# Four layers of graph network: some adjacency tiles kept in SBUF between sweeps, and a ring of four split subtiles for one of eight

## The edit

Four tiles of adj_t, the last of each group (t = 15), get a place of their own in SBUF (keep). They are loaded once, in the last quarter of the first pass, and used there and in the four sweeps. For the groups 0 and 1 the tile t = 14 is kept too, in acc, which is free once the first pass's last weight product is done; these are loaded once in sweep 1. The ring of a_hi and a_lo shrinks from 8 to 4 places. The loads of tiles thus go from 384 to 362. The table place says where each subtile is read from, and last_of which subtile frees a raw buffer.

```diff
--- before.py
+++ after.py
@@ -29,8 +29,10 @@
     UNITS = NG * NG
     US = 2 * CB
     SWEEPS = 4
-    RING = 8
+    RING = 4
     S0 = UNITS * US
+    LAST_T = NB // 2 - 1
+    KEPT2 = 2
 
     ctx = ExitStack()
     with ctx:
@@ -46,6 +48,7 @@
         raw = sb("raw", [P, 4, 2 * CW])
         a_hi = sb("a_hi", [P, RING, CW], F32R)
         a_lo = sb("a_lo", [P, RING, CW], F32R)
+        keep = sb("keep", [P, NG, 2 * CW])
         acc = sb("acc", [P, NB * P])
         prod_t = sb("prod_t", [P, 2, GW])
         w_sb = sb("w_sb", [P, 5, D])
@@ -86,6 +89,7 @@
         ident_made = sem("ident_made")
         eps_made = sem("eps_made")
         tile_in = [sem(f"tile_in{i}") for i in range(4)]
+        kept_in = [sem(f"kept_in{i}") for i in range(NG + KEPT2)]
         stats0_ready = sem("stats0_ready")
         mv0_ready = sem("mv0_ready")
         std0_ready = sem("std0_ready")
@@ -124,14 +128,38 @@
             return S0 + ((sweep - 1) * NG + g) * NS + s
 
         tiles = []
+        place = {}
+        last_of = []
         for u in range(UNITS):
             c, g = u // NG, u % NG
-            tiles += [(adj_t, g, c * GB + t) for t in range(GB)] + [(adj, c, g * GB + t) for t in range(GB)]
+            for t in range(US // 2):
+                n = n_of0(u, 2 * t)
+                source = (adj_t, g, c * GB + t) if t < GB else (adj, c, g * GB + t - GB)
+                stays = t < GB and source[2] == LAST_T
+                for half in range(2):
+                    place[n + half] = (None, g, half) if stays else (len(tiles), None, half)
+                if not stays:
+                    tiles.append(source)
+                    last_of.append(n + 1)
+        S0_TILES = len(tiles)
         for sweep in range(1, SWEEPS + 1):
-            tiles += [(adj_t, g, t) for g in range(NG) for t in range(NB // 2)]
+            for g in range(NG):
+                for t in range(NB // 2):
+                    n = n_of(sweep, g, 2 * t)
+                    stays = g if t == LAST_T else NG + g if t == LAST_T - 1 and g < KEPT2 else None
+                    for half in range(2):
+                        place[n + half] = (None, stays, half) if stays is not None else (len(tiles), None, half)
+                    if stays is None:
+                        tiles.append((adj_t, g, t))
+                        last_of.append(n + 1)
+
+        def kept(i):
+            return keep[:, i, :] if i < NG else acc[:, (i - NG) * 2 * CW:(i - NG + 1) * 2 * CW]
 
         def sub_raw(n):
-            return raw[:, n // 2 % 4, n % 2 * CW:(n % 2 + 1) * CW]
+            m, i, half = place[n]
+            tile = raw[:, m % 4, :] if m is not None else kept(i)
+            return tile[:, half * CW:(half + 1) * CW]
 
         def sub(t, n):
             return t[:, n % RING, :]
@@ -211,8 +239,12 @@
             def load_tile(m):
                 source, g, t = tiles[m]
                 if m >= 4:
-                    sp.wait_ge(sub_lo, 2 * (m - 4) + 2)
+                    sp.wait_ge(sub_lo, last_of[m - 4] + 1)
                 sp.dma_start(raw[:, m % 4, :], source[g, t].rearrange("p b n -> p (b n)")).then_inc(tile_in[m % 4], 16)
+
+            def load_kept(i):
+                source = adj_t[i, LAST_T] if i < NG else adj_t[i - NG, LAST_T - 1]
+                sp.dma_start(kept(i), source.rearrange("p b n -> p (b n)")).then_inc(kept_in[i], 16)
 
             load_x(0)
             load_tile(0)
@@ -227,8 +259,17 @@
             for i, b in enumerate((b1, b2, b3)):
                 sp.dma_start(b_sb[:, i, :], b.rearrange("(a n) -> a n", a=1).to_broadcast([P, D])).then_inc(const_in, 16)
 
-            for m in range(4, len(tiles)):
+            kept_at = {place[n_of0((NG - 1) * NG + g, CB - 3)][0]: g for g in range(NG)}
+            for m in range(4, S0_TILES):
                 load_tile(m)
+                if m in kept_at:
+                    load_kept(kept_at[m])
+            for m in range(S0_TILES, len(tiles)):
+                load_tile(m)
+                for g in range(KEPT2):
+                    if last_of[m] == n_of(1, g, 2 * LAST_T - 3):
+                        sp.wait_ge(z_ready, z_row(NG - 1, 1) + 1)
+                        load_kept(NG + g)
 
             for q in range(NQ):
                 sp.wait_ge(x_upd, 2 * NQ + q + 1)
@@ -260,9 +301,11 @@
             act.activation(table_warm[:, :], eps_sb[:, :], ACT.Sqrt)
 
             def hi(n, accum=None):
-                m = n // 2
-                if n % 2 == 0:
+                m, i, half = place[n]
+                if half == 0 and m is not None:
                     act.wait_ge(tile_in[m % 4], 16 * (m // 4) + 16)
+                if half == 0 and m is None and n < n_of(2, 0, 0):
+                    act.wait_ge(kept_in[i], 16)
                 if n >= RING:
                     act.wait_ge(sub_used, n - RING + 1)
                 if accum is None:
```

## The computation

```python
h = relu(layernorm(x))
x = x + (adj / rowsum(adj)) @ h @ W_in + (adj.T / colsum(adj)) @ h @ W_out
h = relu(layernorm(x))
x1 = silu((adj @ h) @ W1 + b1)
x = x + silu((adj @ x1) @ W1 + b1)
for W, b in ((W2, b2), (W3, b3)):      # relu layers, D = diag(1/sqrt(rowsum(adj + I)))
    h = relu(layernorm(x))
    x = x + relu((D @ (adj + I) @ D) @ h @ W + b)
```

## The kernel as it stood

| | |
|---|---|
| time, median of 3 runs | 1160.04 us (1157.68 to 1160.54) |
| profiled execution | 1157.68 us, span 1155.9 us |
| PE busy | 1122.3 us (97%) |
| DVE busy | 1047.3 us (91%) |
| ACT busy | 893.3 us (77%) |
| DMA moved | 408.28 MB, mean 353 GB/s |
| mean granted TensorE clock | 0.999 of full speed |

### One profiled run, no edit

One profiled execution on the slowest core, in us unless ns is written; L12 is line 12 of the kernel. 1 busy time (PEld: TensorE's weight loads), 2 busy tenths in 40 slices (PEclk: granted clock), 3 DMA queues, 4 the chain that ended last, 5 costly groups with the idle time before them and its releaser, 6 DMA issues.

```text
span 1155.9 us, 14026 instructions
## 1 busy us (share of the span) xinstructions
PE 1122.3 (97%) x5120; PEld 918.7 (79%) x5120; DVE 1047.3 (91%) x1419; ACT 893.3 (77%) x1265; POOL 48.0 (4%) x40
## 2 busy tenths in 40 slices
PE   4999999999999899999999999999999999999997
PEld 4677888888876678888888887878887888888886
DVE  5899999989999998998987999999989999998885
ACT  6888787788778868787777778788777878777663
POOL 0000000000000000000000211201112011100000
PEclk9999999999999999999999999999999999999999
DMA  9999999999988879999999899998999999998994
GB/s 327 338 346 373 361 400 390 353 391 397 357 316 302 308 289 378 382 396 376 392 362 357 316 390 341 354 387 333 365 340 349 370 341 359 358 385 358 368 349 177
DMA packets 58244, 408.28 MB, mean 353 GB/s; under 512 B 6464, under 2 KB 7488, under 8 KB 9024
## 3 DMA queue, kind: packets, MB, share of 16 engines
q1 hardware_dynamic: 58176, 407.40, 92.4%
HBM read 405.27 MB, written 2.10 MB: 352 GB/s over the span
## 4 chain that ended last, share of the span: by engine, by line
PE 73%; DVE 18%; ACT 5%; DMA 2%; issue 2%; ACTq 0%; DVEq 0%
PE bank L605 46%; PE bank L609 23%; DVE a_lo L386 12%; PE bank L616 2%; ACT a_hi L271 2%; DMA raw<-in_adj_dram 1%; PE bank L637 1%; ACT act_raw L304 1%; DVE stats L416 1%; DVE x_sb L483 1%; ACT a_hi L269 1%; DVE h_lo L409 1%; ACT act_raw L295 1%; DMA raw<-in_adj_t_dram 1%; DVE zt L391 1%
## 5 line engine op out<-in xcount | busy, mean ns | idle before, releaser
L386 DVE TENSOR_TENSOR a_lo<-raw,a_hi 128x1024 fp32r<-128x1024 f32 x768 | 899.3, 1218 | 84.2 <-ACT a_hi L269 57.6
L269 ACT ACTIVATE a_hi<-raw 128x1024 fp32r<-128x1024 f32 x512 | 510.6, 1051 | 114.4 <-DMA raw<-in_adj_t_dram 112.9
L605 PE MATMUL bank<-a_hi,h_hi 128*128 128x512 f32 x1536 | 480.5, 394 | 15.5 <-ACT a_hi L271 15.4
L609 PE MATMUL bank<-a_lo,h_hi 128*128 128x512 f32 x1536 | 480.0, 394 | 10.5 <-DVE a_lo L386 8.9
L605 PE MATMUL bank<-a_hi,h_lo 128*128 128x512 f32 x1536 | 474.6, 390 | 0.0
L609 PEld LDWEIGHTS bank<-a_lo,h_hi 128*128 128x128 f32 x1536 | 284.3, 188 | 88.7 <-DVE a_lo L386 32.3
L605 PEld LDWEIGHTS bank<-a_hi,h_hi 128*128 128x128 f32 x1536 | 284.5, 189 | 74.1 <-DVE h_lo L409 14.6
L605 PEld LDWEIGHTS bank<-a_hi,h_lo 128*128 128x128 f32 x1536 | 288.9, 188 | 61.6
L271 ACT ACTIVATE a_hi<-raw 128x1024 fp32r<-128x1024 f32 x256 | 268.4, 1051 | 49.7 <-DMA raw<-in_adj_dram 25.1
L304 ACT ACTIVATE act_raw<-x_sb,lnbias,lnscale 128x128 f32<-128x128 f32 x96 | 39.7, 484 | 40.0 <-DVE lnbias L444 40.0
L251 POOL TENSOR_TENSOR std<-mv,eps_sb 128x4 f32<-128x4 f32 x16 | 17.4, 1087 | 936.1 <-DVE mv L420 936.1
(11 more groups left out here) (50 smaller groups left out, 183.0 us busy)
## 6 DMA issues: line engine op xcount, KB each, us to landing
raw<-in_adj_t_dram SPq DMA_DIRECT2D x320, 1024.0 KB, 6.7
raw<-in_adj_dram SPq DMA_DIRECT2D x64, 1024.0 KB, 7.0
x_sb<-in_x_dram SPq DMA_DIRECT2D x4, 512.0 KB, 11.2
out_dram<-x_sb SPq DMA_DIRECT2D x8, 256.0 KB, 6.6
w_sb<-in_L_gnn_W_dram SPq DMA_DIRECT2D x3, 64.0 KB, 12.8
b_sb<-in_L_gnn_b_dram SPq DMA_DIRECT2D x3, 64.0 KB, 10.8
w_sb<-in_L_gnn_W_in_dram SPq DMA_DIRECT2D x1, 64.0 KB, 13.7
w_sb<-in_L_gnn_W_out_dram SPq DMA_DIRECT2D x1, 64.0 KB, 13.3
```

The source lines that it names most:

```text
L269: act.activation(sub(a_hi, n), sub_raw(n), ACT.Copy).then_inc(sub_hi, 1)
L386: dve.tensor_tensor(sub(a_lo, n), sub_raw(n), sub(a_hi, n).bitcast(F32), ALU.subtract).then_inc(sub_lo, 1)
L605: pe.matmul(bank[half][:, :], weights, hi_a[:, half * GW:(half + 1) * GW], start=start and weights is hi_w, stop=False)
L609: last = pe.matmul(bank[half][:, :], hi_w, lo_a[:, half * GW:(half + 1) * GW], start=False, stop=stop)
```

## Expected

The prediction took TensorE to bound the sweeps, with DMA almost as tight. From 1160 us it took off 8.5 for saved loads and added 2.5 for the smaller ring: 1154 us, range 1144 to 1165.

## Timing with the edit

New time over old: 1.0084, so slower.

The changed kernel takes 1170.02 us (1168.65 to 1171.25, 4 runs) against 1160.29 us before: a ratio of 1.0084, 95% interval 1.0058 to 1.0109, or 9.7 us slower. It moved 385.21 MB instead of 408.28 MB. So the 22 loads are gone, and the kernel is slower all the same. The profiled executions are single ones: before, 1157.68 us (span 1155.9 us), the fastest of its four; after, 1169.13 us (span 1167.3 us). Their spans are 11.4 us apart, the medians 9.7 us.

What follows compares the result with a forecast made beforehand.

Steps and rivals of the forecast that it cites:

- the price of the ring: In the sweeps, the smaller ring caps the lead at four subtiles and costs 1 to 4 us.
- the strongest way to a slower kernel: Ring binds in eight layer norm groups and sixteen first-pass units, about 1 us each: about 1170 us; chance of slower 0.20.
- The other half of that way: In the first pass's sixteen units, TensorE waits about 1 us more in each, with DMA idle meanwhile.
- The saved loads: In the sweeps, 22 fewer loads save 60 us of transfer, nearly all hidden behind TensorE; 7 to 10 us come back.
- The sum 1160 - 8.5 + 2.5: Whole kernel: time before, less the gain from saved loads, plus the smaller ring's cost, gives 1154 us.
- 16 us that TensorE was said to lose: Sweeps, 480 to 1100 us: of 620 us, what 579 us of subtiles and some 25 us of small products leave.
- TensorE does set the pace in the sweeps: In the four sweeps TensorE bounds the kernel at 1.36 us a subtile, with DMA almost as tight beside it.
- The stretch from 340 to 440 us: DVE-bound part of the first pass, VectorE busy for 96.47 us and DMA at 0.85; it gains nothing.

## Review

### Why the prediction was wrong

**The main cause.** The shorter ring made the kernel slower, and it did so alone: with the ring cut from 8 places to 4 and every load left in, the kernel took 1169.34 us against 1160.86 (ratio 1.0085), as slow as the whole change (1170.02 against 1160.29, ratio 1.0084). ACT and VectorE can then finish less work ahead of TensorE, and where VectorE has layer norm work between the subtiles, TensorE has to wait for a_lo: the eight groups with such work took 387.69 us after and 377.14 us before, 10.5 of the 11.4 us between the two profiled executions.

**The step that failed: the price of the ring.** The prediction gave it 1 to 4 us; it was 9.9 us (6.6 to 13.0; the medians are 8.5 us apart). Its argument was that ACT is stopped at each group's start anyway, as it copies the previous product after its fourth subtile and must wait for TensorE to finish that group. This is true of the fourth subtile only. Behind it, in the kernel before, ACT did three subtiles without a wait (from 677.75 us) and VectorE three without a gap (from 680.58 us), and so VectorE entered the layer norm work ahead. With four places ACT must wait for a place again and again: 114.2 us in all between 480 and 1100 us, against 0.8 us before. That wait of 0.8 us was read as "the ring does not bind, so half will do". It said that 8 places are enough; it said nothing about 4.

The size can be estimated from rows. A place is taken when ACT starts on it and free when TensorE has used it. Four places are 4 x 1.36 = 5.4 us of TensorE's time; ACT's 1.06 us and VectorE's 1.23 us go off, and at most 3.2 us of finished work can lie ahead of TensorE. In a layer norm group VectorE has two lots of extra work, each 0.68 + 0.68 + 0.88 + 0.38 + 0.78 (five small operations) + 0.68 = 4.1 us, within some 17 subtiles, in which it gains only 17 x (1.36 - 1.14) = 3.7 us; 1.14 us is one of eleven in a row that took 12.57 us. It thus needs a lead of 8.2 - 3.7 = 4.5 us. With 3.2 us TensorE waits; with eight places the cap is 8.6 us, and between 480 and 1100 us ACT met it once, for 0.8 us; with six it is 5.9 us, and six places measured no loss that can be told from noise (ratio 1.0011, 0.9987 to 1.0036). With eight places for a_hi and four for a_lo only VectorE's 1.23 us goes off, which leaves 4.2 us, just short, and that kernel lost 2.9 us (0.7 to 5.2). The estimate orders these four kernels rightly; it is an estimate, not a measurement, and it is too simple. It leaves out that VectorE also stood idle for 0.47 and 1.06 us within these 17 subtiles, before and after alike, waiting for a_hi. And it fails with the lighter layer norm statistics: these take some 1.5 us off the work of a group, which leaves a need of 3.0 us, under the 3.2, yet the short ring still cost 0.58% there.

**Where the time was lost.** The changed kernel kept pace, one subtile behind, until 640 us, and was nine behind at 1100 us. In sweep 2 a layer norm group went from 46.5 us to 48.4 us, in sweeps 3 and 4 each lost 1.0 us: 1.3 us in the mean of eight. Behind the last of them the two kernels kept the same pace (139.5 us each), although ACT went on waiting for places. The prediction had named this stretch as the strongest way to a slower kernel, with about 1 us lost in each of the eight groups and a time of about 1170 us, and gave it too little weight. The other half of that way, a loss in the first pass with DMA idle, did not come, so that it named nearly the measured time is in part luck: at 300 us both kernels had done 394 a_lo matmuls, and the stretch from 100 to 200 us had the DMA share at 0.98 and 0.99.

The Trainium skill, "Perfetto Trace Analysis", section "Optimization Strategy", says that the same gap returning over a stretch, on the engine that should be saturated, can mean too little SBUF for the next tile. The trace agrees: between 480 and 1100 us TensorE has 38 recorded waits for a_lo, each 1.6 us or shorter, and one step upstream ACT has 274 waits for a place, each 2.1 us or shorter.

**The step that was about right, and did not add.** The saved loads were forecast at 7 to 10 us. With the ring left at 8 places they were worth 6.6 us (4.4 to 8.7); that kernel reads the kept tiles of the sweeps from two tiles in acc, so its transfers and instructions are those wanted, but not its data. With 4 places they were worth nothing that can be told: 1.0084 for the change and 1.0085 for the ring alone, each known to about 0.27%, with the eight layer norm groups at 387.7 us in both traces. The sum 1160 - 8.5 + 2.5 treated two terms as independent that act on the same lead. Either transfers or the ring hold ACT back. Once the ring does, ACT waits 9.7 us for tiles between 620 and 1000 us with all loads in place, instead of 46.1, and sooner transfers only fill the raw buffers. ACT's waits between 480 and 1100 us add up to 135.8 us before and 130.1 us after: the 114.2 us for which it now waits on TensorE stand in place of 87.2 us of waits for tiles, 20.7 us for the layer norm's result from VectorE and 11.9 us for the previous product.

That the forecast of this term came near was partly luck. It took 7 to 10 us out of 16 us that TensorE was said to lose between 480 and 1100 us. That remainder was too large: a weight product was counted as four small matmuls, and the chain shows eight (0.89 us), so the 28 products take 28 x 0.89 = 25 us, and the seven sets of identity products at 1.74 us take 12 us. The two are 37 us and not 25, and about 4 us are left, not 16. With the loads alone saved the eight layer norm groups took 372.9 us against 377.1 us before, 4.2 us less.

**What held.** TensorE does set the pace in the sweeps: with the loads alone saved, a layer norm group of sweep 2 took 45.7 us beside TensorE's own 45.3 us. The stretch from 340 to 440 us, which VectorE bounds, did not change: VectorE was busy for 96.47 us of it before and 96.46 us after. VectorE's layer norm work was understood as what uses the lead up; with three quarters of its statistics of the last two layers left out, the kernel with 4 places went from a ratio of 1.0085 to 0.9996.

**What stays open.** How the ring's price grows with the layer norm work. The traces show that nearly all of it falls in the groups with such work. But with the lighter statistics, which take away only part of that work, the short ring still cost a ratio of 1.0058 (0.9996 / 0.9938), and the intervals are too wide to tell that from 1.0085. In the single traces its price in the eight groups fell from 10.5 to 4.8 us. No run has the ring of 4 with no layer norm work at all.

### What to carry to other kernels

When a wait on a buffer is near zero, that says that the present depth is enough, not that less is. Work out the lead that a smaller depth allows (depth times the consumer's pace, less the producers' own durations) and hold it against the longest lot of extra work that a producer in front of the consumer has to absorb: here 3.2 us against 4.5 us, both estimates. When memory is taken from one buffer to give to another, measure the two halves apart; here one was worth 6.6 us and the other cost 9.9 us, and together they cost as much as the second alone.

### What was not expected of the hardware

Matmul busy time hid half of the loss. Windows from 640 to 1000 us, before and then after:

```profile
640.00:1000.00 360.00, 358.70 (x1662) 295.76 (x1661) 339.19 (x515) 283.28 (x342) 46.25 (x32) 1.00 0.92 353
```

```profile
640.00:1000.00 360.00, 352.81 (x1608) 285.43 (x1607) 335.38 (x516) 287.46 (x337) 47.25 (x32) 1.00 0.84 315
```

PE's busy time fell by 1.6% while 3.2% fewer matmuls were done; the weight loads' busy time fell by 3.5%. The Trainium skill, "Perfetto Trace Analysis", section "Identifying the Most-Contended Engine", calls matmul busy time a poor measure of how close a kernel is to its limit, because pipelined matmuls look smaller in the trace, and names the share of the peak matmul rate and the weight loads' busy share instead. For the weight loads these two rows agree: the count and the weight loads followed the loss, and PE's busy time showed half of it.
